# The recurrence of a selective-state layer writes its states into PSUM, over the decay factors it reads

## The chip, the cores and the metric

The kernel runs on one core of a Trainium2 chip. The metric is the device time of one execution in microseconds; smaller is better. Engines are named as the profile names them: PE (matrix products), DVE (vector), ACT (scalar functions), POOL (GpSimd), SP (starts DMAs). SBUF is the large on-chip memory, PSUM the small one that PE writes to; its eight banks of 128 x 512 float32 are all in use in the part treated here. All arithmetic around the change is float32.

## The reference

Two layers run one after the other on x, 4 sequences of 512 tokens of 512 channels: a selective-state layer (Mamba's recurrence) and a mixture of 16 experts. The change touches only the recurrence of the first. For each channel (512 of them), each of 16 states n and each token t:

```
dA = exp(delta[t] * A[n])
state = state * dA + (delta[t] * u[t]) * B[n, t]
y[t] += state * C[n, t]          # summed over the 16 states
```

B and C depend on token and state, not on the channel. Afterwards y gets D * u, is gated with silu(z), transposed and added to x.

## The kernel before

**Tiling.** Channels lie on the partitions: 4 tiles e of 128 channels, for each of 4 sequences b. A tile with one state is one **step**: 128 x 512 numbers, the 512 tokens along the free axis. There are 4 x 4 x 16 = 256 steps. The 16 states of a tile are worked in four quads q of four steps r; the loop over q is on the chip for the middle two where no code differs between them.

**One step goes through four engines**, coupled by counting semaphores:

- ACT writes dA[r] = exp(delta * A[n]) into one of four PSUM banks (`decay`, lines 755 to 760). Bank r is free again when the scan four steps back is done: it waits for `scan_done`.
- POOL writes dBu = du * B for two steps at a time into a ring of two pairs in SBUF (`scan` of POOL, lines 562 to 576); a pair is free again when both of its scans are done (`scan_done`).
- DVE runs the recurrence as one `tensor_tensor_scan` (`recur`, line 1159): reads dA[r] from PSUM and dBu from SBUF, writes the 512 states into slot r of the SBUF buffer hc. It first waits for `sum_done`, PE's having summed what was in the slot four steps back. Then DVE multiplies the slot in place with the row of C that is broadcast over the partitions in SBUF (`weigh`, line 1165), which increments `hc_ready`.
- PE adds the slot to a PSUM accumulator with an identity matrix as weights (`add`, lines 966 to 969), and increments `sum_done`. A float32 product is two records in the trace.

**Order on DVE.** The order is written out by hand: `four` issues the scan of step r+1 before the product of step r. In the middle of a quad (`between`) stand the convolution of the next sequence (e = 0; three chained operations with two SBUF inputs, line 1109) and the gate of the previous tile (line 1125, reads PSUM and SBUF). At its end (`after`) stand the addition to x (e = 0, line 1129, reads PSUM and SBUF), layer-norm moments, and the low half of the split row (e = 1, line 1140, two SBUF inputs).

**Order on the others.** Each engine works its own list strictly in order. Between the four exponentials of a quad ACT does work for the next or the previous sequence: `conv_in` (e = 0), `silu_u` (after the last quad of e = 0), `copy_xdbl`, `copy_xnT` and `high` (e = 1), `step_in` (e = 2), `step_in`, `step_exp`, `step_log` and `silu_z` (e = 3). Several need another table of functions, which costs a table load there and one back. POOL computes `step_size` (lines 555 to 560: two operations with two SBUF inputs) behind its two products in each quad of e = 0. PE has the products of the projections, transposes and the gate between its sums.

The second layer starts when all engines have passed `scan_over`, and shares no code with the above.

Of the kernel before, what the change touches and what calls it, by code (L numbers as in the profile page):

```python
# [18 lines left out]
L = 512  # L19
# [81 lines left out]
def build(nc, x, ctxT, in_projT, conv_w, conv_b, x_projT, dt_projT, dt_b, A_log, D, gateT, upT, downA, downB, out):  # L101
# [4 lines left out]
    with ExitStack() as ctx:  # L106
        def sb(name, shape, dt=F32):
            return ctx.enter_context(nc.sbuf_tensor(name, shape, dt))

        def pb(name):  # L110
            return ctx.enter_context(nc.psum_tensor(name, [P, 512], F32))

        def sem(name):
            return ctx.enter_context(nc.semaphore(name))
# [31 lines left out]
        Cf = Cb[:].rearrange("p n l -> p (n l)")  # L146
        dBu = sb("dBu", [P, 2, 2, L])
        hc = sb("hc", [P, 4, L])
# [18 lines left out]
        dA = [pb(f"dA{i}") for i in range(4)]  # L167
# [106 lines left out]
        scan_done = sem("scan_done")  # L274
        hc_ready = sem("hc_ready")
        sum_done = sem("sum_done")
# [80 lines left out]
        def first(q):  # L357
            return isinstance(q, int) and q == 0

        def last(q):  # L360
            return isinstance(q, int) and q == SG - 1
# [305 lines left out]
        def _(act):  # L667
# [8 lines left out]
            def conv_in(b, e, d):  # L676

                n = e + 4 * b
                s = e % 2 if d == 2 else 0
                act.wait_ge(inproj_done, n + 1)  # L680
                wait(act, conv_done, n + 1 - d)
                act.activation(xin[:, s, TAPS - 1:], pp[s][:], ACT.Copy)
                act.activation(part(u, b, e), pp[s][:], ACT.Identity, bias=cbias[:, bass.ds(e, 1)],
                               scale=taps[:, bass.ds(e * TAPS + (TAPS - 1), 1)]).then_inc(xin_ready, 1)

            def silu_u(b):
                act.wait_ge(conv_done, 4 * b + 4)
                act.activation(u[:, b % 2], u[:, b % 2], ACT.Silu).then_inc(u_ready, 1)
# [13 lines left out]
            def copy_xdbl(b):  # L702
                act.wait_ge(xproj_done, b + 1)
                wait(act, bc_stored, 16 * b)
                wait(act, dt_done, 4 * b)
                act.activation(xdbl[:], pp[0][0:DR + 2 * DS, :], ACT.Copy).then_inc(xdbl_ready, 1)

            def step_in(b, e, d):

                bank = pp[(e + 1) % 2 if d == 2 else 1]  # L710
                act.wait_ge(dt_done, e + (4 * b + 1))
                act.activation(part(delta, b, e), bank[:], ACT.Abs, bias=dtbias[:, bass.ds(e, 1)])
                act.activation(part(du, b, e), bank[:], ACT.Relu, bias=dtbias[:, bass.ds(e, 1)]).then_inc(dt_read, 1)


            def step_exp(b, lo=0, hi=ET):
                act.wait_ge(dt_read, 4 * b + hi)
                act.activation(delta[:, b % 2, lo:hi], delta[:, b % 2, lo:hi], ACT.Exp, scale=-1.0).then_inc(dt_exp, 1)

            def step_log(b, lo=0, hi=ET):  # L720
                act.wait_ge(dt_exp, 1 if hi < ET else b + 2)
                act.activation(delta[:, b % 2, lo:hi], delta[:, b % 2, lo:hi], ACT.Ln, bias=1.0).then_inc(dt_log, 1)
# [27 lines left out]
            def scan(b, e):  # L750
                act.wait_ge(delta_ready, 4 * b + e + 1)
                act.wait_ge(dve_const, 2)
                start = (4 * b + e) * DS

                def decay(q, r):
                    if start or not first(q):

                        act.wait_ge(scan_done, q * 4 + (start + r - 3))
                    act.activation(dA[r][:], delta[:, b % 2, e, :], ACT.Exp,  # L759
                                   scale=negA[:, bass.ds(q * 4 + (e * DS + r), 1)]).then_inc(dA_ready, 1)  # L760

                def four(q):
                    decay(q, 0)
                    decay(q, 1)
                    if b + 1 < NB:
                        if e == 0:
                            conv_in(b + 1, q, 1)
                        if e == 1 and q == 1:
                            copy_xdbl(b + 1)
                        if e == 3 and q == 1:  # L770
                            step_log(b + 1)
                    decay(q, 2)
                    decay(q, 3)
                    if b == 0 and e == 0 and first(q):
                        step_log(0, 1, ET)
                    if b + 1 < NB:
                        if e == 0 and last(q):
                            silu_u(b + 1)
                        if e == 2 and not first(q):
                            step_in(b + 1, q - 1, 1)  # L780
                        if e == 3 and q == 0:
                            step_in(b + 1, 3, 1)
                            step_exp(b + 1)
                        if e == 3 and q == 2:
                            silu_z(b + 1)
                    if b:
                        if e == 1:
                            if not first(q):
                                copy_xnT(b - 1, q - 1, 1)
                            high(b - 1, q, 1)  # L790
                        if e == 2 and first(q):
                            copy_xnT(b - 1, 3, 1)


                quads(act.Fori, four, straight=e in (1, 3) and b + 1 < NB)
# [273 lines left out]
        def _(dve):  # L1069
# [77 lines left out]
            def scan(b, e):  # L1147
                n = 4 * b + e
                start = n * DS

                def recur(q, r, free=True):

                    dve.wait_ge(dA_ready, q * 4 + (start + r + 1))
                    if r % 2 == 0:
                        dve.wait_ge(dbu_ready, q * 2 + (start // 2 + r // 2 + 1))
                    if free:

                        dve.wait_ge(sum_done, q * 4 + (start + r - 3))
                    dve.tensor_tensor_scan(hc[:, r % 4, :], dA[r][:], dBu[:, (r // 2) % 2, r % 2, :], 0.0,  # L1159
                                           ALU.mult, ALU.add).then_inc(scan_done, 1)  # L1160

                def weigh(q, r):

                    dve.wait_ge(scan_done, q * 4 + (start + r + 1))
                    dve.tensor_tensor(hc[:, r, :], hc[:, r, :], Cf[:, bass.ds(q * (4 * L) + r * L, L)],  # L1165
                                      ALU.mult).then_inc(hc_ready, 1)

                def four(q):
                    if e == 0:
                        dve.wait_ge(c_ready, q * 16 + 16 * (4 * b + 1))  # L1170
                    for r in range(4):
                        if r < 3:
                            recur(q, r + 1, free=start or not first(q))
                        elif not last(q):
                            recur(q + 1, 0)
                        weigh(q, r)
                        if r == 1:
                            between(q)
                    after(q)

                def between(q):
                    if n and first(q):
                        gated(n - 1)
                    if b + 1 < NB:
                        if e == 0:
                            conv(b + 1, q, 1)
                        if e == 3:
                            if first(q):
                                norm_scale(2 * b + 1)
                    if b and e == 1 and first(q):  # L1190
                        norm_scale(2 * b)

                def after(q):
                    if b + 1 < NB:
                        if e == 2 and last(q):
                            dve.wait_ge(x_in, 16 * (b + 2))
                            moments(b + 1)
                    if b:
                        if e == 0:
                            add_x(b - 1, q, 1)  # L1200
                            if last(q):
                                dve.wait_ge(x2_ready, LC * b)
                                moments(b - 1)
                        if e == 1:
                            low(b - 1, q, 1)
                        if e == 2 and last(q):
                            keep_logits(b - 1, pp[0])

                recur(0, 0, free=start > 0)
                quads(dve.Fori, four)  # L1210


# [7 lines left out]
            for b in range(NB):  # L1220
                for e in range(ET):
                    scan(b, e)
# [235 lines left out]
```

## Time and profile before

| | us |
|---|---|
| median of 3 runs (lowest, highest) | 1504.97 (1495.14, 1515.22) |
| span of the profiled execution, first to last instruction | 1504.3 |
| busy in the span: PE, DVE, ACT, POOL | 1197.3, 1172.2, 650.6, 652.1 |
| granted TensorE clock, mean | 0.856 of 2.4 GHz |

The profile comes from one execution. The page gives its span and no separate device time; the span is 0.7 us under the median of the runs, so that sums made against it need no correction of any size. The execution has three parts: the start up to about 44 us (loads, first projections), the recurrence with the work placed in it up to about 720 us, and the experts after that. Busy times of an engine over the whole span mix these; the rows below keep them apart. Matmul records are pipelined and overlap, so that their mean duration is longer than their spacing; the busy time counts overlap once. A DVE operation's record likewise ends a little after the next one has started.

### The profile page before, as it was taken

The numbers are of one execution on the slowest core, as the hardware profiler recorded it, in microseconds if no ns is written. First come the engines' busy times: TensorE is split into PE (matmuls) and PEld (weight loads), VectorE is DVE, ScalarE is ACT, GpSimd is POOL, SyncE is SP. The second block draws the span as 40 slices with busy tenths as digits, with TensorE's granted clock in tenths as the row PEclk, the third lists the DMA queues.
The fourth block names the chain that finished last, engine by engine and source line by source line (L and its number), as shares of the span: only waits on it lengthen the run. The fifth ranks groups of instructions, "written<-read, shape, count | busy, mean of one in ns | idle before, by whom it ended". The sixth has DMA issues, their size and how long they took to land.

```text
span 1504.3 us, 21374 instructions
## 1 busy us (share of the span) xinstructions
PE 1197.3 (80%) x6539; PEld 699.3 (46%) x6539; DVE 1172.2 (78%) x1748; ACT 650.6 (43%) x1118; POOL 652.1 (43%) x367
## 2 busy tenths in 40 slices
PE   5767767776667776676799988699998799979995
PEld 1212122231222212221577665477776677657773
DVE  3899999899999999999576222477667678768883
ACT  5543543336334452332421111355555566556652
POOL 1655575556644576555025576222222222122222
PEclk8777787777878777777799998899999999989998
DMA  3797140013201050000787998999999999999994
GB/s 130 283 299 200 56 175 21 23 49 139 98 14 58 28 195 22 28 7 0 200 197 127 181 207 200 208 273 254 271 268 251 286 286 301 300 247 305 314 301 74
DMA packets 191214, 258.61 MB, mean 172 GB/s; under 512 B 133232, under 2 KB 133360, under 8 KB 180160
## 3 DMA queue, kind: packets, MB, share of 16 engines
q1 hardware_dynamic: 169776, 210.54, 48.1%
q0 software_dynamic: 21104, 45.95, 17.0%
q10 hardware_dynamic: 288, 1.57, 0.3%
q8 instruction: 21, 0.34, 0.1%
q14 instruction: 25, 0.20, 0.0%
HBM read 153.01 MB, written 75.92 MB: 152 GB/s over the span
## 4 chain that ended last, share of the span: by engine, by line
DMA 30%; DVE 27%; issue 16%; PE 11%; POOL 11%; ACT 2%; DVEq 1%; SPq 1%; POOLq 0%; ACTq 0%
DMA out<-yb,dest 26%; DVE hc L1159 12%; DVE hc L1165 9%; POOL dBu L575 5%; PE pu L1030 4%; POOL slots_dram L621 3%; PE yp L968 3%; DMA slots_dram<-xr,slot 2%; POOL out L634 2%; PE py L1043 2%; DVE u L1109 2%; DVE stat L1091 1%; PE pp L898 1%; PE pp L909 1%; DMA rows_dram<-row 1%
## 5 line engine op out<-in xcount | busy, mean ns | idle before, releaser
L968 PE MATMUL yp<-hc,ident 128*128 128x512 f32 x512 | 375.8, 842 | 199.1 <-DVE hc L1165 198.7
L1030 PE MATMUL pu<-xT,up_hl 128*128 128x256 f16 (+3 forms) x4608 | 464.3, 264 | 48.7 <-DVE up_hl L1227 36.4
L1030 PEld LDWEIGHTS pu<-xT,up_hl 128*128 128x128 f16 (+1 forms) x4608 | 424.3, 109 | 99.9 <-issue 48.0
L575 POOL TENSOR_TENSOR dBu<-du,Bb 128x1024 f32<-128x1024 f32 x128 | 341.6, 2670 | 253.6 <-DVE hc L1159 253.5
L634 POOL DMA_INDIRECT out<-yb,dest x111 | 186.2, 1678 | 475.2 <-DMA out<-yb,dest 367.6
L1159 DVE TENSOR_TENSOR_SCAN hc<-dA,dBu 128x512 f32<-128x512 f32 x256 | 308.3, 1209 | 31.6 <-ACT dA L759 31.3
L968 PEld LDWEIGHTS yp<-hc,ident 128*128 128x128 f32 x512 | 102.5, 242 | 451.9 <-DVE hc L1165 423.1
L1165 DVE TENSOR_TENSOR hc<-hc,Cb 128x512 f32<-128x512 f32 x256 | 310.5, 1218 | 0.0
L1043 PE MATMUL py<-dn_hl,a_hl 128*128 128x512 f16 (+1 forms) x999 | 231.4, 385 | 14.1 <-DVE yb L1258 14.1
L759 ACT ACTIVATE dA<-delta,negA 128x512 f32<-128x512 f32 x256 | 167.6, 684 | 140.2 <-DVE hc L1159 139.8
L1227 DVE SCALAR_TENSOR_TENSOR up_hl<-up_raw,up_hl 128x704 f16<-128x704 f32 x200 | 176.9, 886 | 59.0 <-ACT up_hl L819 58.6
L819 ACT ACTIVATE up_hl<-up_raw 128x704 f16<-128x704 f32 x200 | 155.7, 780 | 107.2 <-DMA up_raw<-in_upT 103.2
L1043 PEld LDWEIGHTS py<-dn_hl,a_hl 128*128 128x128 f16 (+1 forms) x999 | 97.6, 99 | 122.9 <-DVE yb L1258 15.3
L838 ACT ACTIVATE a_hl<-a 128x256 f16<-128x256 f32 (+2 forms) x192 | 74.3, 387 | 157.7 <-DVE a L1244 154.2
L832 ACT ACTIVATE sg<-pu 128x256 f32<-128x256 f32 (+2 forms) x192 | 65.8, 343 | 99.3 <-PE pu L1030 98.6
L1244 DVE SCALAR_TENSOR_TENSOR a<-pu,sg 128x256 f32<-128x256 f32 (+2 forms) x192 | 73.2, 381 | 29.9 <-ACT sg L832 28.7
L1255 DVE COPY dest<-meta 128x2 uint32 (+1 forms) x64 | 10.6, 165 | 108.6 <-DMA out<-yb,dest 108.4
L1250 DVE TENSOR_TENSOR a_hl<-a,a_hl 128x256 f16<-128x256 f32 (+2 forms) x192 | 73.5, 383 | 23.5 <-ACT a_hl L838 23.5
L1258 DVE TENSOR_SCALAR yb<-py,meta 128x512 f32<-128x512 f32 x111 | 79.8, 743 | 14.6 <-PE py L1043 13.4
L1234 DVE SCALAR_TENSOR_TENSOR dn_hl<-dn_raw,dn_hl 128x1024 f16<-128x1024 f32 x50 | 61.1, 1222 | 19.6 <-ACT dn_hl L826 19.5
L824 ACT ACTIVATE dn_hl<-dn_raw 128x1024 f16<-128x1024 f32 x50 | 52.8, 1055 | 49.6 <-PE py L1043 49.5
L621 POOL DMA_INDIRECT slots_dram<-xr,slot x64 | 62.6, 977 | 19.6 <-issue 17.7
(144 smaller groups left out, 653.5 us busy)
## 6 DMA issues: line engine op xcount, KB each, us to landing
up_raw<-in_upT SPq DMA_DIRECT2D x50, 1408.0 KB, 7.1
dn_raw<-in_downA SPq DMA_DIRECT2D x50, 512.0 KB
Bb<-bc_dram SPq DMA_DIRECT2D x16, 1024.0 KB, 4.6
Cb<-bc_dram SPq DMA_DIRECT2D x16, 1024.0 KB, 4.7
slots_dram<-pad_row SPq DMA_DIRECT2D x1, 10280.0 KB, 40.2
slots_dram<-pad_row SPq DMA_DIRECT2D x1, 10023.0 KB, 76.2
dn_raw<-in_downB SPq DMA_DIRECT2D x50, 192.0 KB
rows_dram<-row SPq DMA_DIRECT2D x16, 257.0 KB, 3.3
```

The lines of the kernel that those rows point to most:

```text
L575: pool.tensor_tensor(dBu[:, s, :, :], src, Bb[:, bass.ds(q * 4 + 2 * s, 2), :], ALU.mult).then_inc(dbu_ready, 1)
L621: pool.indirect_dma_start(out=slots_dram[:, :], out_offset=bass.IndirectOffsetOnAxis(ap=slot[:, k, t:t + 1], axis=0), in_=xr[:, t, :].bitc ...
L634: pool.indirect_dma_start(out=out[:, :], out_offset=bass.IndirectOffsetOnAxis(ap=dest[:, b.s, t:t + 1], axis=0), in_=yb[:, b.s, t, :], in_ ...
L759: act.activation(dA[r][:], delta[:, b % 2, e, :], ACT.Exp, scale=negA[:, bass.ds(q * 4 + (e * DS + r), 1)]).then_inc(dA_ready, 1)
L819: act.activation(up_hl[:, b.s, 0, k, :], up_raw[:, b.s, k, :], ACT.Copy, scale=WS).then_inc(up_hi, 1)
L968: pe.matmul(yp[n % 2][:], ident[:], hc[:, r, :], start=False, stop=False, skip_group_check=True).then_inc(sum_done, 1)
L1030: mm = pe.matmul(pu[c][0:m, half * TB:half * TB + b.w], up_hl[:, b.s, w, k, half * I + at:half * I + at + m], xT[:, b.s, v * KT + k, 0:b.w ...
L1043: mm = pe.matmul(py[t][:], a_hl[0:m, b.s, v, c, t * P:(t + 1) * P], dn_hl[0:m, b.s, w, c, :], start=(j == 0), stop=(j == len(steps) - 1))
L1159: dve.tensor_tensor_scan(hc[:, r % 4, :], dA[r][:], dBu[:, (r // 2) % 2, r % 2, :], 0.0, ALU.mult, ALU.add).then_inc(scan_done, 1)
L1165: dve.tensor_tensor(hc[:, r, :], hc[:, r, :], Cf[:, bass.ds(q * (4 * L) + r * L, L)], ALU.mult).then_inc(hc_ready, 1)
L1227: dve.scalar_tensor_tensor(out=up_hl[:, b.s, 1, k, :], in0=up_raw[:, b.s, k, :], scalar=WS, in1=up_hl[:, b.s, 0, k, :], op0=ALU.mult, op1= ...
L1258: dve.tensor_scalar(yb[:, b.s, t, :], py[t][:], meta[:, bass.ds(b.m + t, 1), 0].bitcast(F32), None, ALU.mult).then_inc(y_ok, 1)
```

## The change

The scan writes its states into dA[r], the PSUM bank it reads the decay factors from, instead of into hc. The product with C reads dA[r] from PSUM and writes slot r of hc in SBUF. The buffers, the order of the instructions on every engine and their count stay; two waits move:

- ACT's exponential into dA[r] waits for `hc_ready` of the step four back (its product with C), no longer for `scan_done`.
- The wait for `sum_done` of the step four back stands ahead of the product with C, no longer ahead of the scan.

```diff
                 def decay(q, r):
                     if start or not first(q):
 
-                        act.wait_ge(scan_done, q * 4 + (start + r - 3))
+                        act.wait_ge(hc_ready, q * 4 + (start + r - 3))
                     act.activation(dA[r][:], delta[:, b % 2, e, :], ACT.Exp,
                                    scale=negA[:, bass.ds(q * 4 + (e * DS + r), 1)]).then_inc(dA_ready, 1)
...
-                def recur(q, r, free=True):
+                def recur(q, r):
 
                     dve.wait_ge(dA_ready, q * 4 + (start + r + 1))
                     if r % 2 == 0:
                         dve.wait_ge(dbu_ready, q * 2 + (start // 2 + r // 2 + 1))
-                    if free:
+                    dve.tensor_tensor_scan(dA[r][:], dA[r][:], dBu[:, (r // 2) % 2, r % 2, :], 0.0,
+                                           ALU.mult, ALU.add).then_inc(scan_done, 1)
+
+                def weigh(q, r):
+
+                    dve.wait_ge(scan_done, q * 4 + (start + r + 1))
+                    if start or not first(q):
 
                         dve.wait_ge(sum_done, q * 4 + (start + r - 3))
-                    dve.tensor_tensor_scan(hc[:, r % 4, :], dA[r][:], dBu[:, (r // 2) % 2, r % 2, :], 0.0,
-                                           ALU.mult, ALU.add).then_inc(scan_done, 1)
-
-                def weigh(q, r):
-
-                    dve.wait_ge(scan_done, q * 4 + (start + r + 1))
-                    dve.tensor_tensor(hc[:, r, :], hc[:, r, :], Cf[:, bass.ds(q * (4 * L) + r * L, L)],
+                    dve.tensor_tensor(hc[:, r, :], dA[r][:], Cf[:, bass.ds(q * (4 * L) + r * L, L)],
                                       ALU.mult).then_inc(hc_ready, 1)
```

On DVE, the last quad of the first tile (b = 0, e = 0) up to its convolution; a SCALAR_TENSOR_TENSOR that names dA and dBu is the scan. Before:

```order
L1159 SCALAR_TENSOR_TENSOR hc<-dA,dBu 128x512 [waits sum_done,dA_ready,c_ready]
L1165 TENSOR_TENSOR hc<-hc,Cb 128x512 [waits scan_done]
L1159 SCALAR_TENSOR_TENSOR hc<-dA,dBu 128x512 [waits sum_done,dbu_ready,dA_ready]
L1165 TENSOR_TENSOR hc<-hc,Cb 128x512 [waits scan_done]
L1109 SCALAR_TENSOR_TENSOR u<-xin,taps,u 128x512 [waits xin_ready]
L1109 SCALAR_TENSOR_TENSOR u<-xin,taps,u 128x512 [waits conv_tap] x2
```

And with the change:

```order
L1156 SCALAR_TENSOR_TENSOR dA<-dA,dBu 128x512 [waits dA_ready,c_ready]
L1165 TENSOR_TENSOR hc<-dA,Cb 128x512 [waits sum_done,scan_done]
L1156 SCALAR_TENSOR_TENSOR dA<-dA,dBu 128x512 [waits dbu_ready,dA_ready]
L1165 TENSOR_TENSOR hc<-dA,Cb 128x512 [waits sum_done,scan_done]
L1109 SCALAR_TENSOR_TENSOR u<-xin,taps,u 128x512 [waits xin_ready]
L1109 SCALAR_TENSOR_TENSOR u<-xin,taps,u 128x512 [waits conv_tap] x2
```

No instruction changed its place; the operands and the wait for `sum_done` did.

## Rows read from the trace of the kernel before

**Rows 1.** The stretches: us, then busy time of each engine, PEclk, DMA share, GB/s.

```profile
44.00:720.00 676.00, 476.63 (x834) 159.61 (x834) 658.72 (x676) 271.53 (x384) 388.65 (x162) 0.77 0.28 92
720.00:760.00 40.00, 28.68 (x192) 25.32 (x192) 24.03 (x78) 20.43 (x33) 2.49 (x11) 0.74 0.74 201
760.00:1504.00 744.00, 664.68 (x5478) 506.21 (x5476) 475.73 (x967) 332.37 (x665) 249.63 (x179) 0.95 1.01 244
```

**Rows 2.** Waits of the whole span: who for whom, us in total, times, longest us.

```profile
POOL dBu L575 <- DVE hc L1159: 253.5, 108, 4.7
PE yp L968 <- DVE hc L1165: 198.7, 171, 4.8
ACT dA L759 <- DVE hc L1159: 139.8, 86, 4.0
...
DVE hc L1159 <- ACT dA L759: 31.3, 11, 19.2
```

**Rows 3.** DVE's groups in 44 to 720 us: count | busy us, mean ns of one | idle before.

```profile
L1165 DVE TENSOR_TENSOR hc<-hc,Cb 128x512 f32<-128x512 f32 x256 | 310.5, 1218 | 0.0
L1159 DVE TENSOR_TENSOR_SCAN hc<-dA,dBu 128x512 f32<-128x512 f32 x256 | 308.3, 1209 | 31.6 <-ACT dA L759 31.3 <-issue 0.3
L1109 DVE SCALAR_TENSOR_TENSOR u<-xin,taps,u 128x512 f32 x18 | 17.6, 979 | 1.7 <-DVE u L1109 0.3
L1109 DVE SCALAR_TENSOR_TENSOR u<-xin,taps,u 128x512 f32<-128x512 f32 x18 | 15.5, 863 | 0.4
```

**Rows 4.** Single lines of DVE: durations in ns as least/median/most.

```profile
L1165 DVE TENSOR_TENSOR hc<-hc,Cb x256: 657/773/2837, 45.3 to 716.1; 128x512 f32<-128x512 f32 x128
...
L1159 DVE TENSOR_TENSOR_SCAN hc<-dA,dBu x256: 1190/1209/1225, 43.1 to 714.4; 128x512 f32<-128x512 f32 x128
...
L1129 DVE TENSOR_TENSOR xs<-pp,xs x16: 675/678/692, 222.9 to 721.7; 128x512 f32<-128x512 f32 x10, 128x512 f32 x6
...
L1109 DVE SCALAR_TENSOR_TENSOR u<-xin,taps,u x48: 734/752/2832, 11.7 to 430.2; 128x512 f32<-128x512 f32 x30, 128x512 f32 x18
```

**Rows 5.** Timeline, one pair of steps: start us, duration us, engine, line.

```profile
250.17 0.66 DVE L1165 TENSOR_TENSOR hc<-hc,Cb 128x512 f32<-128x512 f32 x1
250.39 2.64 POOL L575 TENSOR_TENSOR dBu<-du,Bb 128x1024 f32<-128x1024 f32 x1 [2.42 <-DVE hc L1159]
250.75 1.21 DVE L1159 TENSOR_TENSOR_SCAN hc<-dA,dBu 128x512 f32<-128x512 f32 x1
...
251.88 1.70 DVE L1165 TENSOR_TENSOR hc<-hc,Cb 128x512 f32<-128x512 f32 x1
253.50 2.31 DVE L1109 SCALAR_TENSOR_TENSOR u<-xin,taps,u 128x512 f32<-128x512 f32 x3
```

**Rows 6.** Timeline: DVE reading PSUM and SBUF while POOL works.

```profile
222.35 1.71 POOL L558 TENSOR_TENSOR delta<-delta,du  x1
222.86 0.68 DVE L1129 TENSOR_TENSOR xs<-pp,xs 128x512 f32<-128x512 f32 x1
...
223.46 1.21 DVE L1159 TENSOR_TENSOR_SCAN hc<-dA,dBu 128x512 f32<-128x512 f32 x1
...
224.23 1.26 POOL L560 TENSOR_TENSOR du<-delta,u  x1 [0.17 <-POOL delta L558]
```

**Rows 7.** ACT's groups in 44 to 720 us, columns as in rows 3.

```profile
L759 ACT ACTIVATE dA<-delta,negA 128x512 f32<-128x512 f32 x254 | 166.3, 684 | 140.2 <-DVE hc L1159 139.8
L759 ACT ACT_TABLE_LOAD x11 | 14.1, 1283 | 0.2
...
L699 ACT ACTIVATE sz<-xs,nmr,rstd 128x512 f32<-128x512 f32 x12 | 8.8, 802 | 0.0
...
L688 ACT ACTIVATE u<-u 128x2048 f32<-128x2048 f32 x3 | 5.7, 1911 | 18.8 <-DVE u L1109 18.8
```

**Rows 8.** Timeline: ACT kept by PE's product, and the scan behind it.

```profile
279.12 0.59 ACT L706 ACTIVATE xdbl<-pp 48x512 f32<-48x512 f32 x1 [6.14 <-PE pp L898]
279.62 1.29 ACT L759 ACTIVATE dA<-delta,negA 128x512 f32<-128x512 f32 x2
...
280.51 1.22 DVE L1159 TENSOR_TENSOR_SCAN hc<-dA,dBu 128x512 f32<-128x512 f32 x1 [3.32 <-ACT dA L759]
```

**Rows 9.** Timeline of PE's weight loads, sums back to back.

```profile
312.91 0.19 PEld L968 LDWEIGHTS yp<-hc,ident 128*128 128x128 f32 x1 [0.36 <-issue]
313.34 0.19 PEld L968 LDWEIGHTS yp<-hc,ident 128*128 128x128 f32 x1 [0.24 <-issue]
...
323.19 0.34 PEld L968 LDWEIGHTS yp<-hc,ident 128*128 128x128 f32 x1 [0.52 <-issue]
324.04 0.34 PEld L968 LDWEIGHTS yp<-hc,ident 128*128 128x128 f32 x1 [0.52 <-DVE hc L1165]
```

More of the change, by code:

```diff
@@ L1155, in recur @@
                         dve.wait_ge(dbu_ready, q * 2 + (start // 2 + r // 2 + 1))
-                    if free:
-                        dve.wait_ge(sum_done, q * 4 + (start + r - 3))
-                    dve.tensor_tensor_scan(hc[:, r % 4, :], dA[r][:], dBu[:, (r // 2) % 2, r % 2, :], 0.0,
+                    dve.tensor_tensor_scan(dA[r][:], dA[r][:], dBu[:, (r // 2) % 2, r % 2, :], 0.0,
                                            ALU.mult, ALU.add).then_inc(scan_done, 1)
@@ L1164, in weigh @@
                     dve.wait_ge(scan_done, q * 4 + (start + r + 1))
-                    dve.tensor_tensor(hc[:, r, :], hc[:, r, :], Cf[:, bass.ds(q * (4 * L) + r * L, L)],
+                    if start or not first(q):
+                        dve.wait_ge(sum_done, q * 4 + (start + r - 3))
+                    dve.tensor_tensor(hc[:, r, :], dA[r][:], Cf[:, bass.ds(q * (4 * L) + r * L, L)],
                                       ALU.mult).then_inc(hc_ready, 1)
@@ L1172, in four @@
                         if r < 3:
-                            recur(q, r + 1, free=start or not first(q))
+                            recur(q, r + 1)
                         elif not last(q):
@@ L1207, in after @@
                             keep_logits(b - 1, pp[0])
-                recur(0, 0, free=start > 0)
+                recur(0, 0)
                 quads(dve.Fori, four)
```

## The prediction

> **What bounds the kernel now.** I read the stretches first. Between 44 and 720 us DVE is busy 658.7 of 676 us, PE 476.6, POOL 388.7, ACT 271.5 [rows 1]. The list of waits says the same from the other side: POOL, PE and ACT wait for DVE's scan or product for 253.5, 198.7 and 139.8 us, while DVE's scan waits 31.3 us for ACT, 19.2 of it once, at the first step [rows 2]. So in this part DVE sets the pace, and what is taken off it comes off the time until another engine is late. The 744 us of the experts and the 40 us between are not touched [rows 1].
>
> The groups of DVE show what is odd: the product with C averages 1218 ns, as long as the scan at 1209 ns [rows 3], but its shortest is 657 ns and its longest 2837, whereas the scan stays between 1190 and 1225 [rows 4]. The timeline tells why. The product at 250.17 takes 0.66 us; POOL's dBu starts at 250.39 and ends at 253.03; the scan at 250.75, which overlaps it, takes its usual 1.21; the product at 251.88 takes 1.70 and ends at 253.58 [rows 5]: it got going when POOL ended (253.03, then some 0.55 us). An operation of DVE with two SBUF inputs stands still while POOL works on SBUF. One with a PSUM input does not: the addition to x, PSUM and SBUF in, started at 222.86 in the middle of POOL's 1.71 us at 222.35 and took 0.68 [rows 6]; all 16 of its kind lie between 675 and 692 ns [rows 4]. The new product has exactly this form.
>
> **The change, part by part.**
>
> *Product with C.* 256 products go from 1218 ns [rows 3] to the 678 ns of the PSUM-and-SBUF form [rows 4]: 256 x 0.540 = 138.2 us less. All of it is on DVE, which has no slack. The uncontended form in SBUF takes 657 ns, so that reading PSUM costs 21 ns. The Trainium skill's page "VectorE: DVE Perf Modes", section on the TRN2 errata, speaks against the change here: it gives an operation that reads PSUM a fixed part of 120 cycles against 58 from SBUF. At that page's 0.96 GHz its 62 cycles would be an estimated 65 ns, and the saving 127 us instead of 138; the rows show 21 ns, and the sum goes by them.
>
> *Scan into PSUM.* No row shows DVE writing PSUM. Bounds: nothing, since the scan already reads PSUM, is steady, and takes 1209 ns for 512 elements, about twice the time per element of the product, so that a read and a write of the bank can alternate; from above in the ordinary case the 21 ns that the other access to PSUM costs. I take the upper one: 256 x 0.021 = +5. A much slower write is a rival below.
>
> *The convolution and the low half.* They keep two SBUF inputs, and today the product ahead of them waits out POOL for them. The 36 operations of the convolution cost 33.1 us against 36 x 0.752 = 27.1 unhindered [rows 3, 4], 6 us of hindrance. Afterwards one unhindered step is 1.13 us (scan to product, 250.75 to 251.88 [rows 5]) plus 0.60 (addition to scan, 222.86 to 223.46 [rows 6]) = 1.73 us. In a quad of e = 0, POOL has 2 x 2.64 + 1.71 + 1.26 = 8.3 us of work [rows 5, 6] and DVE 4 x 1.73 + some 2.3 + 0.6 = 9.8. As `step_size` stands behind the second dBu, the next dBu starts about 1.8 us late and would then hold SBUF when the convolution begins, some 2 us for each of the 12 convolutions, 24 at most; less than nothing would be the 6 us that go. I take +12. At e = 1 the dBu in question (2.6 us from the end of the scan) ends about when the low half starts (0.60 + 1.13 + 0.60 + two small copies): 0.
>
> *ACT's wait moves later.* Bank r is now freed by the product, three operations after the scan, and DVE's steps are shorter. Behind the exponential that is so released ACT may have an interlude; the exponential after it is due three steps on, 3 x 1.73 = 5.2 us. Of these two exponentials take 1.4 [rows 7] and the semaphores about 0.1, which leaves 3.7 us. `step_log` (1.91 us by the like-sized silu_u, and two table loads of 1.28) is 4.5, `silu_z` (4 x 0.8 and two loads) is 5.7 [rows 7]: late by 0.8 and 2.0 us, three times each, 8. `copy_xdbl` already keeps the scan for 3.3 us [rows 8], since ACT waits 6.1 us for PE; I add 1.5 for each of three. `silu_u` of the first sequence adds 1. Together +14; from 0 (the products of PE come earlier too) to +30, should `high` and `copy_xnT` of e = 1 add 12 times 1.3.
>
> *The wait for sum_done* moves from ahead of the scan to ahead of the product two places on: looser by one scan. DVE shows no wait for it now.
>
> *PE.* Its sums arrive every 1.73 instead of 2.4 us. Back to back they need 2 x 0.43 = 0.86 us at the full clock and 2 x 0.855 = 1.71 at the half one (both levels in [rows 9]). At half clock projections on top make PE late for a while; hc has four slots. I take +3, from 0 up.
>
> *POOL.* A pair of steps gives 3.5 us for a dBu of 2.64; the ring of two pairs leaves 4.1 us from release to need. No cost. Removing the product's claim on SBUF can only help POOL.
>
> The sum: -138 + 5 + 12 + 0 + 14 + 3 = -104; 1504.3 - 104 = **1400 us**. The span stands 0.7 us under the median of the runs, which needs no correction.
>
> **Range of this case.** Unknowns low: 5 of scan writes gone, -6 at the convolution, ACT 0, PE 0: 1504 - 138 - 6 = 1360. High: +24, +30, +10, +5 = -69: 1435. The runs of one kernel spread by about 10 us to either side of the median.
>
> **The rivals.**
>
> 1. *PE becomes the bound at half clock.* At 0.77 [rows 1] PE is granted the full clock only part of the time. If it stayed at the half one, 634 float32 records of 512 columns x 0.855 [rows 9] make 542 us in this part, the small ones at least 37 more: 580, some 600 with the quads where DVE has more. Instead of 676 that gives 1504 - 76 = 1428. For it: half-clock sums need 1.71 of DVE's 1.73 us. Against it: where sums came densely the trace shows 0.43 us, the full clock, at 312.91 [rows 9], and PE will be denser. Chance 0.12.
>
> 2. *Writing the bank it reads slows the scan (slower than before).* Place: 256 scans, all on DVE. If read and write do not share the two slots of each element, the scan's 1.21 us grows; at twice the time it costs 256 x 1.13 = 289 us. Sum: 1504 - 138 + 289, with ACT and PE no longer late, 1655. It decides from 1.13 + 0.54 = 1.67 us between scan and product on; with one more slot (half as long again) the two cancel at about 1510. For it: no row shows a DVE write to PSUM. Against it: PSUM serves the addition at half the scan's time per element with 21 ns extra. Chance 0.04 slower, 0.03 about level.
>
> 3. *The late banks starve the scan.* ACT's interludes, PE-fed ones at e = 1 above all, stop DVE more often than costed: 12 quads x 2 us at e = 1, 12 at e = 3 x 1, on top of the 14: about 1440. For it: ACT waited 6.1 us for PE [rows 8] with three steps of slack. Against it: ACT is busy only 271.5 of 676 us [rows 1]. Chance 0.09.
>
> 4. *The product still waits for POOL* since C is in SBUF: then nothing is saved, 1505 to 1515. Against it stand all 16 additions within 17 ns of each other and all scans within 35 [rows 4]. Chance 0.02.
>
> **How the numbers follow.** The forecast has the remaining 0.70. Rivals 1 and 3 lie at 1428 and 1440 and belong to the same side. The range of 8 in 10 takes the forecast's 1366 up to 1440; rivals 2 and 4 and the tail of 3 are left out. Two per cent, about what a measurement of this kernel tells from no change, is 30 us: below 1475 is faster. Faster 0.92 (all but rivals 2 and 4 and a little more), within 2% 0.04, slower 0.04.
>
> **What would show it.** Right: the product's group with a mean of about 678 ns and no long ones; scans at 1.19 to 1.25 us; the part of the recurrence ending near 616 us; POOL's wait for the scan shrinking by some 100 us; the convolution's mean up from 0.75 to 0.92 towards 1.2 us; DVE's wait for dA at about 45 us, the new pieces before `silu_z` and `step_log` at e = 3. Wrong: a scan above 1.3 us, a wait of the product for `sum_done` in long runs of half clock, products over 1 us, or an expert part that no longer takes about 744 us.

## The result, and the profile after

| | before | with the change |
|---|---|---|
| median of 4 runs, us (lowest, highest) | 1503.04 (1495.14, 1515.22) | 1379.22 (1370.16, 1386.04) |
| span of the profiled execution | 1504.3 | 1368.0 |
| recurrence: start of the first scan to end of the last product | 673.7 | 550.2 |
| from there to the end | 787.5 | 774.7 |

The ratio is 0.9159, with a 95% interval of 0.9098 to 0.922. Forecast was 1400, with 1366 to 1440 around it.

The two lower rows of the table are read off the traces: first scan at 43.1 in both, last product ending at 716.8 and 593.3 us. They matter for what follows. The same code's recurrence repeated to 1.4 us (the change, 550.2 and 548.8) and 0.2 us (the last version below, 528.1 and 527.9), while the experts' part, which no kernel here changes, took between 770.6 and 798.6 us in the ten profiles of kernels that leave nothing out. So the mechanisms are read from the recurrence, and totals from kernels timed several times.

DVE's groups between 44 and 593.4 us, which answer to [rows 3] (count | busy us, mean ns of one | idle before):

```profile
L1156 DVE TENSOR_TENSOR_SCAN dA<-dA,dBu 128x512 f32<-128x512 f32 x256 | 310.3, 1218 | 41.5 <-ACT dA L759 41.4
L1165 DVE TENSOR_TENSOR hc<-dA,Cb 128x512 f32<-128x512 f32 x256 | 170.5, 671 | 0.0
L1109 DVE SCALAR_TENSOR_TENSOR u<-xin,taps,u 128x512 f32<-128x512 f32 (+1 forms) x36 | 38.1, 1058 | 2.2 <-DVE u L1109 0.3
...
L1140 DVE TENSOR_TENSOR row<-xn,row 128x512 f16<-128x512 f32 x12 | 11.5, 956 | 0.0
```

And single lines, as in [rows 4] (least/median/most ns):

```profile
L1165 DVE TENSOR_TENSOR hc<-dA,Cb x256: 664/672/678, 45.3 to 592.6; 128x512 f32<-128x512 f32 x128
...
L1156 DVE TENSOR_TENSOR_SCAN dA<-dA,dBu x256: 1197/1219/1232, 43.1 to 590.9; 128x512 f32<-128x512 f32 x128
```

The product, 657 to 2837 ns before, now lies within 14 ns: nothing holds it up any more. The scan's record is 9 ns longer; it averages 1218 ns in `e3` below too, where the scan writes SBUF, so the place alone does not explain it. The convolution and the low half, which kept their two SBUF inputs, became slower. The whole stretch (us, then busy time of PE, weight loads, DVE, ACT, POOL, granted clock, DMA share, GB/s) beside [rows 1]:

```profile
44.00:593.40 549.40, 394.08 (x824) 134.79 (x825) 524.38 (x674) 276.25 (x384) 338.99 (x162) 0.91 0.34 113
```

DVE is still the busiest by far, 524 of 549 us. POOL lost 50 us of busy time, though its work is unchanged, and the granted clock of PE was 0.91 instead of 0.77. The waits, beside [rows 2] (who for whom, us, times, longest):

```profile
POOL dBu L575 <- DVE dA L1156: 191.1, 106, 5.2
PE yp L968 <- DVE hc L1165: 155.4, 179, 4.3
ACT dA L759 <- DVE hc L1165: 142.1, 141, 2.4
...
DVE dA L1156 <- ACT dA L759: 41.4, 19, 19.2
```

Everyone still waits for DVE. Its own waiting, always for ACT, went from 31.3 to 41.4 us, 19.2 of it at the first step in both.

### The profile page after: what moved, and what is told of

Its sections match the earlier page's. It is cut to its first block, busy times and chain, and to the rows that moved or that the text cites. A ratio compares the mean times of both kernels' runs of the same rounds, so it can differ in the third digit from the quotient of the medians.

```text
span 1368.0 us, 21443 instructions
## 1 busy us (share of the span) xinstructions
PE 1112.8 (81%) x6539; PEld 671.8 (49%) x6539; DVE 1040.0 (76%) x1748; ACT 654.7 (48%) x1118; POOL 609.0 (45%) x367
## 4 chain that ended last, share of the span: by engine, by line
DMA 35%; DVE 22%; issue 17%; PE 12%; POOL 6%; ACT 5%; DVEq 1%; POOLq 0%; SPq 0%; ACTq 0%
DMA out<-yb,dest 33%; DVE dA L1156 12%; PE yp L968 5%; DVE hc L1165 4%; POOL slots_dram L621 3%; PE pu L1030 3%; DVE u L1109 3%; POOL out L634 3%; DVE stat L1091 1%; PE py L1043 1%; DMA slots_dram<-xr,slot 1%; PE pp L909 1%; PE pp L898 1%; ACT dA L759 1%; ACT sz L699 1%
## 5 line engine op out<-in xcount | busy, mean ns | idle before, releaser
L968 PE MATMUL yp<-hc,ident 128*128 128x512 f32 x512 | 313.4, 714 | 155.7 <-DVE hc L1165 155.4
L634 POOL DMA_INDIRECT out<-yb,dest x111 | 192.7, 1736 | 454.8 <-DMA out<-yb,dest 351.3
L575 POOL TENSOR_TENSOR dBu<-du,Bb 128x1024 f32<-128x1024 f32 x128 | 300.8, 2352 | 191.3 <-DVE dA L1156 191.1
L1156 DVE TENSOR_TENSOR_SCAN dA<-dA,dBu 128x512 f32<-128x512 f32 x256 | 310.3, 1218 | 41.5 <-ACT dA L759 41.4
L968 PEld LDWEIGHTS yp<-hc,ident 128*128 128x128 f32 x512 | 88.6, 210 | 362.9 <-DVE hc L1165 346.0
L759 ACT ACTIVATE dA<-delta,negA 128x512 f32<-128x512 f32 x256 | 171.0, 686 | 142.4 <-DVE hc L1165 142.1
L1165 DVE TENSOR_TENSOR hc<-dA,Cb 128x512 f32<-128x512 f32 x256 | 170.5, 671 | 0.0
L1255 DVE COPY dest<-meta 128x2 uint32 (+1 forms) x64 | 10.1, 158 | 88.7 <-DMA out<-yb,dest 88.7
```

The costliest lines, as they stand in the source:

```text
L575: pool.tensor_tensor(dBu[:, s, :, :], src, Bb[:, bass.ds(q * 4 + 2 * s, 2), :], ALU.mult).then_inc(dbu_ready, 1)
L634: pool.indirect_dma_start(out=out[:, :], out_offset=bass.IndirectOffsetOnAxis(ap=dest[:, b.s, t:t + 1], axis=0), in_=yb[:, b.s, t, :], in_ ...
L759: act.activation(dA[r][:], delta[:, b % 2, e, :], ACT.Exp, scale=negA[:, bass.ds(q * 4 + (e * DS + r), 1)]).then_inc(dA_ready, 1)
L968: pe.matmul(yp[n % 2][:], ident[:], hc[:, r, :], start=False, stop=False, skip_group_check=True).then_inc(sum_done, 1)
L1156: dve.tensor_tensor_scan(dA[r][:], dA[r][:], dBu[:, (r // 2) % 2, r % 2, :], 0.0, ALU.mult, ALU.add).then_inc(scan_done, 1)
L1165: dve.tensor_tensor(hc[:, r, :], dA[r][:], Cf[:, bass.ds(q * (4 * L) + r * L, L)], ALU.mult).then_inc(hc_ready, 1)
```

## The experiments

**Theory:** the gain comes from the product's having one input outside SBUF, which frees it from POOL's long operations. **Rivals:** the place where the scan writes matters; the SBUF product is slow for another reason; the moved waits do it. "Recurrence" is measured as in the table above. Each kernel ran once beside the kernel before, so that totals of single runs have no interval; the last two were timed in rounds. `e1`, `e2`, `e3` and `e5` leave out part of the computation and give other numbers, which can change how the tokens are spread over the experts, so their totals can't be compared with the others.

### The two halves of the change, apart

`e1_product_psum_only`: the scan goes to scratch slots in SBUF, the product reads the decay factors from PSUM; the states never reach the sums.

```diff
-                    dve.tensor_tensor_scan(dA[r][:], dA[r][:], dBu[:, (r // 2) % 2, r % 2, :], 0.0,
+                    dve.tensor_tensor_scan(xnT[:, 1, :] if r % 2 else hs[:], dA[r][:], dBu[:, (r // 2) % 2, r % 2, :], 0.0,
```

> The changed kernel with the scan writing to two scratch slots in SBUF; the product still reads the PSUM bank, in which then stand the decay factors and not the states (so the sums are of other numbers). Waits and order are those of the change. Theory (the gain comes from the product having one input outside SBUF, so that it no longer stands still while POOL works): product 0.67 us without long ones, recurrence (first to last scan) about 548 us as with the change, total near 1370 to 1385. Rival (the gain comes from the scan writing PSUM in place, freeing the SBUF write side): product near 1.2 us, total near 1500.

Measured: product 668 ns on average, recurrence 547.8 us, total 1354.1. The product's line:

```profile
L1166 DVE TENSOR_TENSOR hc<-dA,Cb x256: 658/667/685, 44.2 to 589.1; 128x512 f32<-128x512 f32 x128
```

`e2_scan_psum_only`: the scan in place in PSUM, the product with both inputs in SBUF, a row of ones in place of the states.

```diff
-                    dve.tensor_tensor(hc[:, r, :], dA[r][:], Cf[:, bass.ds(q * (4 * L) + r * L, L)],
+                    dve.tensor_tensor(hc[:, r, :], hs[:, 0, :], Cf[:, bass.ds(q * (4 * L) + r * L, L)],
```

> The other half: the scan writes PSUM in place as in the change, and the product reads a constant row of SBUF in place of the states (so the sums are of other numbers), thus two SBUF inputs as before. Theory: products at 0.66 us when POOL is idle and 1.7 when not, mean about 1.2, total near 1500 or a little more, since ACT's wait is late too. Rival (scan's place matters): total near 1380.

Measured: recurrence 674.1 us, total 1508.0. DVE's groups of the whole span, and one line:

```profile
L1158 DVE TENSOR_TENSOR_SCAN dA<-dA,dBu 128x512 f32<-128x512 f32 x256 | 310.1, 1217 | 35.5 <-ACT dA L760 33.3 <-POOL dBu L576 2.2
L1167 DVE TENSOR_TENSOR hc<-hs,Cb 128x512 f32<-128x512 f32 x256 | 307.7, 1207 | 0.0
...
L1167 DVE TENSOR_TENSOR hc<-hs,Cb x256: 665/676/2831, 45.2 to 716.3; 128x512 f32<-128x512 f32 x128
```

The four combinations, recurrence in us:

| | product reads SBUF | product reads PSUM |
|---|---|---|
| scan writes SBUF | 673.7 (before) | 547.8 |
| scan writes PSUM | 674.1 | 550.2 (the change) |

The columns differ by 124 to 126 us, the rows by 0 to 2. The kernel before alone has the old waits; `e4` below puts the later one of them at 2.2 us. The scan's place is worth nothing by itself; it is only what lets the product read the states from PSUM.

### Is it POOL that holds the product up?

`e3_before_pool_short`: the kernel before, POOL's operation cut from 512 to 32 columns of each row; the rest of dBu keeps old numbers.

```diff
-                        src = du[:, b % 2, e, :].unsqueeze(1).to_broadcast([P, 2, L])
-                        pool.tensor_tensor(dBu[:, s, :, :], src, Bb[:, bass.ds(q * 4 + 2 * s, 2), :],
+                        w = L if start == 0 and first(q) else 32
+                        src = du[:, b % 2, e, 0:w].unsqueeze(1).to_broadcast([P, 2, w])
+                        pool.tensor_tensor(dBu[:, s, :, 0:w], src, Bb[:, bass.ds(q * 4 + 2 * s, 2), 0:w],
```

> The kernel before, with POOL's product dBu cut to 32 of 512 columns after the first quad (the rest of the buffer keeps old numbers). Theory (hindrance by POOL's long operations): the product with two SBUF inputs falls from 1218 to about 665 ns without being touched, the recurrence to some 545 us or below, since the convolution is unhindered too, total near 1370. Rival (the SBUF form is slow by itself, or waits for DMA or PE): product stays near 1.2 us, total near 1500.

Measured: recurrence 533.3 us. DVE's groups in it:

```profile
L1166 DVE TENSOR_TENSOR hc<-hc,Cb 128x512 f32<-128x512 f32 x256 | 175.0, 689 | 0.0
L1110 DVE SCALAR_TENSOR_TENSOR u<-xin,taps,u 128x512 f32<-128x512 f32 (+1 forms) x36 | 27.0, 749 | 2.2 <-DVE u L1110 0.3
```

The product, untouched, fell from 1218 to 689 ns, and the convolution from 921 to 749. So the time was the wait for POOL's long operations, not the form as such, DMA, or PE. The granted clock was 0.91 in this recurrence too and 0.89 in e1's; it was 0.77 in e2's.

`e5_after_pool_short`: the same cut in the changed kernel.

> The changed kernel with POOL's product dBu cut to 32 of 512 columns after the first quad (the rest of the buffer keeps old numbers). Theory: what the hindrance still costs is in the convolution and the low half alone, 13 and 3 us, so the recurrence goes from 550 to about 535, with the wait for ACT still near 41 us; beside the run of the kernel before with the same cut (533 us) it shows what the late bank costs at this pace, product form aside: 41 against 32 us of waiting. Rival (POOL's pace or ring paces DVE too): well under 530.

Measured: recurrence 535.1 us, convolution 748 ns, low half 682 ns. Of the 15.1 us under the change's 550.2, the convolution gives 11.2 (38.1 to 26.9) and the low half 3.3 (11.5 to 8.2): this is the hindrance that the change leaves. POOL's pace costs nothing else. Set beside e3 it also shows that with POOL's operations short the old form takes 533.3 us and the new one 535.1: without the hindrance the change is worth nothing, so all of its gain comes from the hindrance.

### The moved wait alone

`e4_before_late_bank`:

```diff
-                        act.wait_ge(scan_done, q * 4 + (start + r - 3))
+                        act.wait_ge(hc_ready, q * 4 + (start + r - 3))
```

> The kernel before with only ACT's wait moved from the scan to the product. At the old pace of 2.4 us a step the ring has more slack. Theory: DVE's wait for ACT rises from 31.6 us to at most 40, total near 1505. If the late bank alone costs 10 us or more also at the old pace, the wait for ACT would be over 42 us.

Measured: DVE waits 35.5 us for ACT instead of 31.3, recurrence 675.9, 2.2 us longer; total 1491.5 beside 1496.6 of the kernel before. With the change the wait is 22.2 us beyond the first step (41.4 less 19.2) against 12.1 before. How much of that is the moved wait and how much the faster pace can be read from e3 and e5, which both run at the fast pace: beyond the first step DVE waits 14.1 us for ACT with the old wait (32.4 less 18.3) and 21.2 with the moved one (40.4 less 19.2). So the moved wait costs about 7 us at this pace, and the pace alone about 2.

### A version that beats both

The convolution is the same case as the product, so the same remedy offers itself. `f1_conv_psum`: ACT writes its first term in place into the PSUM bank of the projection, DVE accumulates there; PE's next projection waits for `conv_done` and stands at the end of the quad.

```diff
-                act.activation(part(u, b, e), pp[s][:], ACT.Identity, bias=cbias[:, bass.ds(e, 1)],
+                act.activation(pp[s][:], pp[s][:], ACT.Identity, bias=cbias[:, bass.ds(e, 1)],
...
-                    ins = dve.scalar_tensor_tensor(out=part(u, b, e), in0=xin[:, s, k:k + L],
-                                                   scalar=taps[:, bass.ds(e * TAPS + k, 1)], in1=part(u, b, e),
+                    ins = dve.scalar_tensor_tensor(out=part(u, b, e) if k == TAPS - 2 else pp[s][:],
+                                                   in0=xin[:, s, k:k + L],
+                                                   scalar=taps[:, bass.ds(e * TAPS + k, 1)], in1=pp[s][:],
```

> The change, plus the same idea for the convolution: ACT writes its first term in place into the PSUM bank of the projection, and the three chained operations of DVE accumulate there, the last one into u. The bank is then free only after the convolution, so PE's next projection waits for it and stands at the end of the quad. Theory: the 36 operations in the recurrence go from 1.04 us on average to 0.75 or less, recurrence 550 to about 538, total near 1365. Rival (PE, kept by the bank, makes its sums late, and DVE waits for them): convolution faster, but a wait for sum_done of equal size, recurrence near 550 or above.

Measured: the convolution takes 749 ns, and yet the recurrence 579.2 us, total 1399.7. The rival's size was right, its wait was not: DVE waits not for PE's sums but for ACT, 76.8 us, and ACT for PE's projection. From the timeline (start us, duration us):

```profile
204.71 0.60 ACT L682 ACTIVATE xin<-pp 128x512 f32<-128x512 f32 x1 [10.10 <-PE pp L888]
205.20 0.75 ACT L683 ACTIVATE pp<-pp,cbias,taps 128x512 f32<-128x512 f32 x1
205.86 1.91 ACT L759 ACTIVATE dA<-delta,negA 128x512 f32<-128x512 f32 x3
206.69 1.23 DVE L1157 TENSOR_TENSOR_SCAN dA<-dA,dBu 128x512 f32<-128x512 f32 x1 [4.32 <-ACT dA L759]
```

ACT sat 10.1 us before the projection it had to copy, with three exponentials behind it, and the scan starved for 4.3 us.

`f4_conv_psum_early`: the projection goes back to its place between the second and third sum.

> As f1, but PE's projection stays where the change has it, between the second and third sum of a quad, waiting there for the convolution. In f1 it stood behind the fourth sum; ACT waited up to 10.1 us for it with the exponential of the third step behind, and DVE lost 4 to 5 us in each quad of e = 0. Theory (the late projection, through ACT and its list in order, starved the scan): that wait is gone, DVE's wait for ACT is back near 41 us, recurrence about 538, total near 1365. Rival (holding the bank over the convolution is what costs, wherever the projection stands): recurrence stays over 565.

Measured: recurrence 538.9 us, DVE's wait for ACT 37.3, as forecast. Its total in the one run, 1381.8, says little: the experts took 798.6 us of it.

`f2_conv_psum_pool_product` and `f3_pool_product` give the product of step r = 1 to POOL, on top of f1 and of the change:

```diff
+            def weigh_one(n, q):
+                pool.wait_ge(scan_done, q * 4 + (n * DS + 2))
+                if n % ET == 0:
+                    pool.wait_ge(c_ready, q * 16 + 16 * (n + 1))
+                pool.tensor_tensor(hc[:, 1, :], hc[:, 1, :], Cf[:, bass.ds(q * (4 * L) + L, L)],
+                                   ALU.mult).then_inc(w_ready, 1)
```

> As f1, and one product with C in four (step r = 1) is done by POOL: its scan writes SBUF, and POOL multiplies there. DVE loses 64 products of 0.59 us spacing, 38 us; POOL gets 64 operations of about 1.27 us, 6.0 us of work in a quad of 6.3 (9.0 of 9.2 at e = 0). Theory: DVE still sets the pace, recurrence 505 to 515, total near 1340. Rival (POOL becomes the bound, since it works its list in order): DVE waits for dBu, recurrence over 530.

> The change, and POOL does the product of step r = 1 as in f2, but the convolution keeps its two SBUF inputs. Theory: POOL now holds SBUF nearly all the time at e = 0, so the convolution (36 operations, 1.04 us on average with the change) is hindered more, over 1.3 us each; recurrence 525 to 540, worse than f2 by more than the 12 us that f1 gives by itself. Rival (hindrance does not grow with POOL's load): f2 and f3 differ by 12 us or less.

Measured: recurrence 572.2 and 559.5 us; both theories missed, with DVE waiting 96.1 and 63.8 us for ACT. DVE's wait for late dBu, which f2's rival had named, is only 0.7 and 2.7 us. In f3 the convolution was hindered more, as forecast, 1348 ns on average. f2 carries the misplaced projection of f1, so that the two can't be compared for the convolution.

`f5_conv_psum_pool_early` puts PE's work of mid-quad ahead of the sum that waits for POOL, on top of f4.

> As f4, with the product of step r = 1 on POOL, and PE's work in the middle of the quad put ahead of that step's sum, since the sum now waits for POOL. Theory (in f2 and f3 PE's work behind the late sum kept ACT, and ACT the scan): DVE waits for ACT 40 to 50 us instead of 96, recurrence 500 to 520, total near 1335. Rival (POOL, 6 to 9 us of work in a quad of 6.3 to 9.2, is too late for PE and so for ACT in any order): DVE's wait stays over 70 us, recurrence over 545.

Measured: recurrence 528.1 us. The wait for ACT is 48.9 us, within the forecast; the recurrence is 8 us over it, and the total, 1358.9, 24 over. Of the 38 us of product spacing taken off DVE (64 x 0.59), 11.6 went to more waiting for ACT, 9.3 to waiting for PE's sum of the slot and 2.7 to the low half, now held up more; 10.8 of the 14 left show in the recurrence.

Both were then timed in five rounds on one chip.

> The changed kernel as it is, timed in five rounds for comparison with g2 on the same chip: ratio to the kernel before 0.91 to 0.92, recurrence 550 us as in its first profile, since that part has repeated to within 2 us, the rest of the spread lying in the experts.

> The version of f5 (convolution accumulating in PSUM, the product of step r = 1 on POOL, PE's work ahead of the late sum) in five rounds: its recurrence took 528 us against 550, the experts are the same code. Theory: 22 us less than g1, a ratio about 0.015 lower, 0.90. If the experts' part takes back what the recurrence gives, the ratios agree.

| | median of 6 runs, us | ratio to before (95%) | recurrence | rest |
|---|---|---|---|---|
| the change | 1373.21 | 0.9150 (0.9100 to 0.9201) | 548.8 | 775.7 |
| with f5's version | 1358.11 | 0.9043 (0.8989 to 0.9096) | 527.9 | 783.9 |

The further version is 15 us faster than the change, and the two intervals do not meet; expected were 22 us. In the profiles its recurrence is 20.9 us shorter and its experts' part 8.2 longer, which is within the spread of that part.

## Why the prediction was right, and where its terms were off

- **Bound.** DVE set the pace before and does now. Right: its busy share of the stretch is 98% before and 95% after.
- **Product.** Forecast -138, measured -140.0 (310.5 to 170.5 us): 671 ns on average instead of 678. Reading PSUM costs next to nothing: where the scan writes SBUF, the shortest product is 657 ns with both inputs in SBUF (before) and 658 with one in PSUM (e1). The 7 ns more of the change (664) also stand in e2 (665), whose product reads SBUF alone, so they come with the scan's write to PSUM. The 21 ns of the prediction set the shortest product against the median of another operation. The 65 ns estimated from the Trainium skill's page "VectorE: DVE Perf Modes", section on the TRN2 errata, do not show in these records.
- **Scan into PSUM.** Forecast +5, measured +2.0 in the records, and nothing in the spacing: scan to product is 1.13 us as before (45.92 to 47.05), and from the start of one scan to the start of the next the median is 1717 ns with the change and 1716 in e3, which has neither PSUM write nor long POOL operations. The rival of a slow write in place is excluded: 1197 to 1232 ns.
- **Convolution.** Forecast +12, measured +4.9 (33.2 to 38.1). The mechanism is the one described: 

```profile
53.45 1.22 DVE L1156 TENSOR_TENSOR_SCAN dA<-dA,dBu 128x512 f32<-128x512 f32 x1
...
55.17 1.26 POOL L560 TENSOR_TENSOR du<-delta,u  x1 [0.17 <-POOL delta L558]
...
56.39 2.35 POOL L575 TENSOR_TENSOR dBu<-du,Bb 128x1024 f32<-128x1024 f32 x1
...
56.88 4.20 DVE L1109 SCALAR_TENSOR_TENSOR u<-xin,taps,u 128x512 f32 x3
```

  The dBu was released at 54.67 by the end of the scan that began at 53.45, started 1.7 us late (forecast 1.8), and the convolution took 4.20 us instead of the 2.53 of the same quad in e5. But the twelve quads do not lose some 2 us each. Beside e5, two lose 1.7 us, one 1.5, six 0.9 to 1.1 and three 0.15 or less, 11.2 together, of which the kernel before already lost 6.3, all in three quads of the first sequence. The term was mis-sized for two reasons. In three of the twelve quads no `step_size` stands ahead of that dBu (POOL has it in three quads of four, not in each as the kernel's description has it), and there it is not late. In the six DVE has an operation more ahead of the convolution, the gate or the addition to x, so that more of the dBu is over when the convolution begins: one such dBu started at 193.68 and the convolution at 194.77, 1.1 us later instead of 0.5. POOL's operations are also shorter than assumed, 2.35 instead of 2.64 us and 1.27 instead of 1.71, since those were taken from rows in which POOL was itself held up.
- **Low half.** Forecast 0, measured +3.4. The step that failed took for granted that a scan stands between the release of the dBu and the low half. In the last quad of a tile there is none: the dBu runs from 259.55 to 261.90 and the low half, started at 260.69, takes 1.76 us. Three tiles have such a quad, 3 x 1.1.
- **ACT's late bank.** Forecast +14, measured +10.1. Behind `silu_z` the wait was 1.96 us in each of three cases (forecast 2.0), behind `step_log` 0.27 (0.8), and behind the first `silu_u` 1.66 (1). `copy_xdbl` did not cost 1.5 more each: its three waits sum to 8.6 us against 8.8 before, one of them in [rows 8], probably since PE's work, which it waits for, moved forward as well; that was not tested.
- **PE.** Forecast +3; DVE never waits for `sum_done` before a product. The rival of PE at half clock has fallen: the granted clock was 0.91 in the recurrence.
- **POOL.** No cost, as forecast. The sign given for it missed: its wait for the scan shrank by 62 us (253.5 to 191.1) and not by some 100, since its own dBu took 41 us less (337.0 to 296.2), which the prediction left open.
- **Sum.** Counted from the start of each DVE operation to the start of the next, the product gives -140.2, the scan -1.1, the convolution +4.9, the low half +3.3, the waits for ACT +10.1 and all the rest -0.6: together the -123.5 us by which the recurrence shrank. The forecast sum was -104, so the gain was forecast 19.5 too small: scan, convolution, ACT and PE were taken 20 too high together, the product's gain 2 too low and the low half 3 too low. The recurrence ended at 593.3 us and not near 616. That accounts for most of the 21 us between 1400 and the measured median of 1379. In the profile another 12.8 us lie in the experts' part, which spreads as far with unchanged code.
- **Range and chances.** The lower end of the terms was 1360, the stated range starts at 1366; and rivals 2 and 4 have 0.09, which leaves 0.91 for faster and not the 0.92 given. Neither bears on the result.

## What to carry to other kernels

When an operation's shortest and longest records lie far apart, look at what another engine does during the long ones before counting it as work: here 45% of the time of one of the two main operations on the bound engine was waiting, and one operand in PSUM took it away. The hindrance moves to whatever keeps the old form, so look at its neighbours next. And when a buffer is freed later, or a bank held longer, follow the engine that works its list in order behind it: the three versions that lost time here (f1 to f3) lost it mostly through ACT, which stood before something else.

## What the runs showed of the hardware that was not expected

- The hindrance is mutual. POOL's dBu took 2675 ns on average before and 2352 (2336 to 2368) with the change, without any edit to it.
- A DVE scan whose output is the PSUM bank it reads runs at the same spacing as one that writes SBUF, 1.13 us for 512 elements to the product behind it. That product then takes some 7 ns longer, whether it reads PSUM (664 ns at least, the change) or SBUF (665, e2); reading PSUM alone costs 1 ns (658 in e1 against 657).
- TensorE's granted clock in the recurrence was 0.77 in every kernel with the hindered product (before, e2, e4) and 0.83 to 0.91 in those without: 0.89 to 0.91 in the change, e1, e3, e5 and f4, and 0.83 to 0.86 in f1, f2, f3 and f5. PE's busy share hardly differed, 70% before against 72% with the change. Its sums came 1.7 us apart most often with the change (117 of 255), and before more often 2.8 (65) than 1.7 (39). Why the clock differs was not tested.
